# Attention scores as plain fp32 products in place of three passes over high and low halves

## The chip, the cores and the metric

The kernel runs on all 8 cores of one Trainium2 chip (two dies of four cores). There is no exchange between cores: each takes 1024 tokens of one batch entry, and its 128 context rows. The metric is device time of the slowest core in microseconds, the median of several runs. Engines are named as in the profile: PE is TensorE's matmul side, PEld its weight load, DVE is VectorE, ACT ScalarE, POOL GpSimd, SP SyncE.

## The reference, cut to what matters

x is (4, 2048, 512), the context (4, 128, 512), 16 heads of 32. Both stages work on a layer-normalised x and add their result to x.

```python
# cross attention, q = layernorm(x), k = v = context
qp = q @ w_q.T + b_q ; kp = k @ w_k.T + b_k ; vp = v @ w_v.T + b_v      # 16 heads of 32
attn = softmax(einsum('bhtd,bhsd->bhts', qh, kh) * 32 ** -0.5)
x = x + einsum('bhts,bhsd->bhtd', attn, vh) @ out_w.T + out_b
# feed-forward
x = x + tanh(layernorm(x) @ weight @ aux_weight1 @ aux_weight2 + bias)
```

## The kernel before, in words

**Tiles and stages.** A core works through four tiles t = 0 to 3 of 256 tokens. A step is written as name.t.n. For a tile PE does XT (transpose of normalised x, 2 steps), Q (queries, 4 steps of 128 features), S (scores, one step for each half of 8 heads), T (transpose of probabilities, one step for each of 8 units; where DVE transposes and a DMA moves them, for the first half of tiles 1 and 2, there is none), X (context, 2 halves), O (output projection, 2), Z (transpose for the feed-forward, 2) and F (feed-forward, 2, in the last tile 3). Ahead of tile 0 the weights arrive, w0, w1 and w2 are folded into one (W), and keys (K, KT) and values (V) are computed.

**Precision.** Dense products run in fp32r, a single-pass form of fp32. To keep precision each operand is split: ACT or another engine writes the high half (a cast to fp32r), DVE or POOL the rest as the low half (operand minus high half), and PE adds three products: high x high, low x high, high x low. The queries: `queries_high` (ACT, L505 to L513, instruction on L512) adds the bias and writes the high half, `queries_low` (DVE, L579, instruction on L581) the low half. The keys: `keys_high` (ACT, L483) and `keys_low` (DVE, L550), once. Transposes (L684, L771), the context product (L788) and the held products that keep PE busy during loading (L649) are plain fp32 already.

**A score step.** `scores` (L750) waits for the low halves of keys and queries, and for the exponentials that have the score banks free: S.t.1 waits for unit 3 of the same tile, S.t.0 for unit 7 of the tile before. Then it goes over 4 slots (2 chunks of features by 2 sub-tiles of tokens), 3 passes and 4 heads. A head has 32 features, so each matmul uses 32 rows of the array at a row position of its own, and the four heads write to four PSUM banks (0 to 3). That is 48 matmuls for a step, each with a weight load of 128 columns and 128 moving columns, and 8 steps.

**Softmax.** For each of 8 units (4 slots) of a tile: DVE takes the negated maxima (L561), ACT the exponentials with their sums in 4 instructions (L491), DVE the reciprocals (L566), POOL the product with them (L465).

**What sets the order.** Every engine follows a list written out by hand (`ORDER`), and each step waits on semaphores that count the steps of others. Nothing overtakes in a list. PSUM banks 4 to 7 go round among the other steps of PE; a step waits until the one that had its bank four steps ago has been read, and for Q that is the low half of the queries (`has_been_read`, L272).

Of the kernel before, what the change touches and what calls it, by code (L numbers as in the profile page):

```python
# [28 lines left out]
ALU = mybir.AluOpType  # L29
# [48 lines left out]
        fhi.0.2 fhi.0.3 fhi.1.0 xhi.0.0 xhi.0.1 fhi.1.1 hi.wq.1 hi.wq.3 hi.wo.0 fhi.1.2 fhi.1.3 qhi.0.0 qhi.0.1  # L78
        khi.0.0 hi.wo.2 qhi.0.2 xhi.1.0 xhi.1.1 qhi.0.3 exp.0.0 exp.0.1 qhi.1.0 qhi.1.1 exp.0.2 exp.0.3 qhi.1.2
        qhi.1.3 xhi.2.0 xhi.2.1 hi.wo.1 exp.0.4 exp.0.5 exp.0.6 exp.0.7 copy.0.1 qhi.2.0 qhi.2.1 copy.0.2 exp.1.0  # L80
        exp.1.1 exp.1.2 exp.1.3 copy.0.7 qhi.2.2 qhi.2.3 chi.0.0 chi.0.1 exp.1.4 exp.1.5 exp.1.6 exp.1.7 xhi.3.0
        xhi.3.1 zhi.0.0 copy.1.5 exp.2.0 exp.2.1 exp.2.2 exp.2.3 qhi.3.0 qhi.3.1 qhi.3.2 tanh.0.0 chi.1.0 chi.1.1
        exp.2.4 exp.2.5 qhi.3.3 exp.2.6 exp.2.7 zhi.0.1 zhi.1.0 copy.2.4 exp.3.0 exp.3.1 exp.3.2 copy.2.5 tanh.0.1
# [8 lines left out]
        hi.wv.0 flo.1.1 hi.wv.2 flo.1.2 flo.1.3 klo.0.0 qlo.0.0 qlo.0.1 qlo.0.2 xnorm.2.0 xlo.1.0 xlo.1.1 max.0.0  # L92
        max.0.1 max.0.2 max.0.3 qlo.0.3 lo.wv.2 xnorm.2.1 qlo.1.0 qlo.1.1 hi.wo.3 hi.wv.1 rec.0.0 xstat.3.0 lo.wo.3
        rec.0.1 rec.0.2 qlo.1.2 qlo.1.3 max.0.4 max.0.5 xlo.2.0 max.0.6 xlo.2.1 max.0.7 rec.0.3 rec.0.4 rec.0.5
        vals.0.0 copy.0.0 xnorm.3.0 rec.0.6 rec.0.7 qlo.2.0 qlo.2.1 max.1.0 max.1.1 copy.0.3 copy.0.4 rec.1.0
        max.1.2 max.1.3 rec.1.1 copy.0.5 copy.0.6 rec.1.2 tp.1.0 tp.1.1 rec.1.3 tp.1.2 qlo.2.2 qlo.2.3 tp.1.3
# [775 lines left out]
```

## Time and profile before

| | us |
|---|---|
| median of 3 runs (150.84 to 153.1) | 151.1 |
| span of the profiled execution, slowest core (5) | 149.0 |
| spans of its eight cores | 147.9 to 149.0 |
| what lies between that span and the median | 2.1 |
| PE busy | 141.7 |
| DVE busy | 117.9 |
| ACT busy | 90.7 |
| POOL busy | 75.4 |

The execution's own time is its span; the median of runs also covers what lies around the first and last instruction. In timeline rows the first number is the start in us from the span's start, the second the stretch from the first start to the last end; "x48" counts instructions, and brackets tell idle time of the engine just before and what ended it. In rows of groups come busy time and mean ns of one, then idle time before. Matmuls overlap: a row of matmuls that run one behind the other is longer than their spacing by the length of the last one.

### The profile page before, as it was taken

To read this page: it belongs to the slowest core of one execution; us is meant where nothing else is said; L and a number is where in the kernel's file an instruction comes from. 1 tells how busy PE (TensorE), PEld (TensorE's weight loads), DVE (VectorE), ACT (ScalarE), POOL (GpSimd) and SP (SyncE) were. 2 spreads that over 40 slices of the span, in tenths; PEclk is the share of its full clock that TensorE was granted. 3 is DMA by queue.
4 is the path that set the end of the run, shared out by engine and by line. 5 is a ranking of instruction groups with operands and counts; after the bars stand their busy time and mean duration, and the time that the engine had idled before them with its cause. 6 is when DMAs were issued, how large, how long until landed. Compare 5 with 4: busy or idle time off the path is not lost.

```text
span 149.0 us, 3445 instructions; the slowest of 8 cores (147.9 to 149.0 us)
## 1 busy us (share of the span) xinstructions
PE 141.7 (95%) x1222; PEld 119.9 (80%) x1222; DVE 117.9 (79%) x247; ACT 90.7 (61%) x342; POOL 75.4 (51%) x77
## 2 busy tenths in 40 slices
PE   7999999999999899999999999999999999999960
PEld 7977776889999889877888979888878895888860
DVE  1549799799999998999979889889668796467550
ACT  3034580652569999797965993959888856011430
POOL 1762311504992899772066550446699990071330
PEclk9999999999999999999999999999999999999996
DMA  5999999999100000002947005836020012000214
GB/s 143 179 331 307 292 346 352 308 290 298 45 4 2 4 0 0 7 0 49 202 98 218 7 2 142 185 69 244 0 75 0 3 68 75 0 0 0 75 70 141
DMA packets 8224, 17.26 MB, mean 116 GB/s; under 512 B 1040, under 2 KB 1296, under 8 KB 7952
## 3 DMA queue, kind: packets, MB, share of 16 engines
q1 hardware_dynamic: 8208, 17.05, 39.0%
q8 instruction: 10, 0.16, 0.5%
q14 instruction: 6, 0.05, 0.1%
HBM read 12.85 MB, written 4.19 MB: 114 GB/s over the span
## 4 chain that ended last, share of the span: by engine, by line
PE 71%; DMA 7%; SPq 6%; ACT 6%; DVE 5%; issue 2%; POOL 1%; DVEq 0%; ACTq 0%
PE ps L662 49%; PE ps L760 7%; DMA w_raw<-in_w 7%; PE ps L771 6%; SPq L414 5%; PE ps L788 5%; ACT probs L491 4%; PE ps L684 3%; DVE neg_max L561 1%; POOL w_lo L301 1%; DVE xn L308 1%; ACT q L512 1%; DVE xn_t L576 1%; DVE q L581 0%; SPq L403 0%
## 5 line engine op out<-in xcount | busy, mean ns | idle before, releaser
L491 ACT ACTIVATE probs<-ps,neg_max 128x128 f32<-128x128 f32 x128 | 45.1, 403 | 6.5 <-DVE neg_max L561 6.5
L465 POOL TENSOR_TENSOR probs<-probs,rden 128x512 f32<-128x512 f32 x32 | 32.8, 1046 | 15.0 <-DVE rden L566 15.0
L491 ACT ACTIVATION_READ_ACCUMULATOR probs<-ps,neg_max 128x1 f32 x128 | 31.0, 242 | 0.0
L561 DVE TENSOR_REDUCE neg_max<-ps 128x4 f32<-128x512 f32 x32 | 20.3, 677 | 0.8 <-PE ps L760 0.8
L662 PE MATMUL ps<-xn_t,wq_hi 128*128 128x256 f32 x128 | 19.7, 285 | 0.1
L662 PE MATMUL ps<-wo_hi,ctx_o 128*128 128x512 f32 x64 | 17.1, 396 | 0.4 <-ACT ctx_o L499 0.2
L662 PEld LDWEIGHTS ps<-xn_t,wq_hi 128*128 128x128 f32 x128 | 16.7, 188 | 0.6 <-DVE probs_t L392 0.3
L459 POOL TENSOR_TENSOR rstd<-ve,minus_half 128x1 f32<-128x1 f32 x8 | 4.6, 582 | 18.6 <-DVE ve L625 18.6
L662 PEld LDWEIGHTS ps<-wo_hi,ctx_o 128*128 128x128 f32 x64 | 11.6, 188 | 3.0 <-issue 0.8
L760 PEld LDWEIGHTS ps<-keys,q 32*128 32x128 f32 x384 | 11.4, 186 | 2.6 <-issue 2.6
L760 PE MATMUL ps<-keys,q 32*128 32x128 f32 x384 | 12.5, 274 | 0.5 <-ACT probs L491 0.4
L771 PE MATMUL ps<-ident,probs 128*128 128x128 f32 x96 | 12.2, 274 | 0.0
L771 PEld LDWEIGHTS ps<-ident,probs 128*128 128x128 f32 x96 | 10.8, 141 | 0.8
L344 POOL TENSOR_TENSOR x_sb<-x_sb,b_o 128x512 f32<-128x512 f32 x8 | 10.5, 1336 | 0.0
L301 POOL TENSOR_TENSOR w_lo<-w_raw,w_hi 128x512 fp32r<-128x512 f32 x5 | 6.4, 1281 | 8.0 <-ACT w_hi L296 4.7
L662 PE MATMUL ps<-xn_t,wq_lo 128*128 128x256 f32 x64 | 10.1, 279 | 0.0
L301 POOL TENSOR_TENSOR wv_lo<-wv_raw,wv_hi 128x512 fp32r<-128x512 f32 x3 | 4.0, 1328 | 10.3 <-DVE wv_hi L296 10.3
L518 ACT CAST zn_t_hi<-ps 128x512 fp32r<-128x512 f32 x6 | 3.5, 587 | 9.3 <-PE ps L684 9.2
L512 ACT ACTIVATE q<-ps,b_q 128x256 fp32r<-128x256 f32 x16 | 7.5, 535 | 2.7 <-PE ps L662 2.7
L356 POOL TENSOR_TENSOR work<-work,x_sb 128x512 f32<-128x512 f32 x4 | 5.2, 1290 | 7.7 <-ACT work L523 7.7
L523 ACT ACTIVATE work<-work 128x512 f32<-128x512 f32 (+1 forms) x9 | 5.3, 584 | 5.9 <-DVE work L595 5.9
L392 DVE COPY probs_t<-ps 128x512 f32<-128x512 f32 x13 | 8.5, 681 | 0.4 <-PE ps L771 0.3
(106 smaller groups left out, 311.4 us busy)
## 6 DMA issues: line engine op xcount, KB each, us to landing
w_raw<-in_w SPq DMA_DIRECT2D x8, 256.0 KB, 9.2
x_sb<-in_x SPq DMA_DIRECT2D x4, 512.0 KB, 11.8
passed<-probs SPq DMA_DIRECT2D x8, 256.0 KB, 4.8
probs_t<-passed SPq DMA_DIRECT2D x2, 1024.0 KB, 5.9
out_y<-work SPq DMA_DIRECT2D x7, 256.0 KB, 2.5
w_raw<-in_w_t SPq DMA_DIRECT2D x4, 256.0 KB, 7.0
wk_raw<-in_wk_t SPq DMA_DIRECT2D x4, 256.0 KB, 8.9
wq_raw<-in_wq_t SPq DMA_DIRECT2D x4, 256.0 KB, 11.8
```

The source lines that it names most:

```text
L301: eng.tensor_tensor(lo[w][:, part], raw[w][:, part], hi[w][:, part].bitcast(F32), ALU.subtract).then_inc(whole_lo[w] if w in WHOLE else w_ ...
L344: eng.tensor_tensor(x_sb[t][:, s], x_sb[t][:, s], b_o[:], ALU.add).then_inc(biased, 1)
L392: copy(dst, bank("T", t, n).rearrange("p (i b k) -> p i b k", i=SLOTS, b=BLOCKS)).then_inc(copied[n], 1)
L414: sp.dma_start(raw[w][:, int(k)], weight_in[w][int(k)]).then_inc(in_w[w][int(k)], 16)
L465: nc.gpsimd.tensor_tensor(unit(t, n), unit(t, n), by_row, ALU.mult).then_inc(norm_done, 1)
L491: last = nc.scalar.activation(unit(t, n)[:, :, i], scores, ACT.Exp, bias=neg_max[:, n, i:i + 1], accum_out=den[:, n, i:i + 1])
L512: nc.scalar.activation(q[t % 2][HI][:, c], bank("Q", t, c)[:, 0:TOK], ACT.Identity, bias=b_q[:, c:c + 1]).then_inc(q_hi, 1)
L561: nc.vector.tensor_reduce(neg_max[:, n], by_slot(ps[:, SCORE_BANKS[n % HG]]), AX.X, ALU.max, negate=True).then_inc(max_done, 1)
L662: last = nc.tensor.matmul(dst, lhs(a, k), rhs(b, k), start=(j == 0 and k == 0), stop=(j == len(passes) - 1 and k == C - 1))
L760: last = nc.tensor.matmul(by_slot(ps[:, SCORE_BANKS[h]])[:, i], q[t % 2][a][rows, CH * half + c, s * P:(s + 1) * P], keys[b][rows, CH * ha ...
L771: last = nc.tensor.transpose(by_slot(dst)[:, i], src, ident[:])
L788: last = nc.tensor.matmul(dst[HD * h:HD * (h + 1), c * TOK:(c + 1) * TOK], vals[:, f:f + HD], by_token(probs_t[half][:, :, h], c), start=T ...
```

## The change

Queries and keys are kept whole in fp32 (one tile each in place of two), the low halves and their DVE instructions go, and the score step makes one plain fp32 product for each slot and head: 16 matmuls in the program in place of 48. The ACT instructions stay, under other names (`qbias`, `kscale`), and write fp32. The score step and the reuse of the Q banks wait for ACT's result in place of DVE's. All lists keep their order; the 16 `qlo` and the one `klo` are taken out of DVE's list. The output tiles of ACT and the matmul operands are the only ones whose type changes.

```diff
-        keys = [sb(f"keys{h}", [P, C, KEYS], F32R) for h in (HI, LO)]
+        keys = sb("keys", [P, C, KEYS])
-        q = [[sb(f"q{h}{i}", [P, C, TOK], F32R) for h in (HI, LO)] for i in range(2)]
+        q = [sb(f"q{i}", [P, C, TOK]) for i in range(2)]
...
-            "Q": lambda eng, t, c: wait(eng, q_lo, C, t, c),
+            "Q": lambda eng, t, c: wait(eng, q_done, C, t, c),
...
-            def keys_high(*_):
+            def scale_keys(*_):
                 act.wait_ge(ready["KT"], 1)
-                nc.scalar.mul(keys[HI][:].rearrange("p c k -> p (c k)"), ps[:, KT_BANK], SCALE).then_inc(k_hi, 1)
+                nc.scalar.mul(keys[:].rearrange("p c k -> p (c k)"), ps[:, KT_BANK], SCALE).then_inc(keys_done, 1)
...
-                nc.scalar.activation(q[t % 2][HI][:, c], bank("Q", t, c)[:, 0:TOK], ACT.Identity,
-                                     bias=b_q[:, c:c + 1]).then_inc(q_hi, 1)
+                nc.scalar.activation(q[t % 2][:, c], bank("Q", t, c)[:, 0:TOK], ACT.Identity,
+                                     bias=b_q[:, c:c + 1]).then_inc(q_done, 1)
...
-            def keys_low(*_):
-                dve.wait_ge(k_hi, 1)
-                flat = "p c k -> p (c k)"
-                nc.vector.scalar_tensor_tensor(out=keys[LO][:].rearrange(flat), in0=ps[:, KT_BANK], scalar=SCALE,
-                                               in1=keys[HI][:].rearrange(flat).bitcast(F32), op0=ALU.mult,
-                                               op1=ALU.subtract).then_inc(k_lo, 1)
...
-            def queries_low(t, c):
-                wait(dve, q_hi, C, t, c)
-                nc.vector.scalar_tensor_tensor(out=q[t % 2][LO][:, c], in0=bank("Q", t, c)[:, 0:TOK],
-                                               scalar=b_q[:, c:c + 1], in1=q[t % 2][HI][:, c].bitcast(F32),
-                                               op0=ALU.add, op1=ALU.subtract).then_inc(q_lo, 1)
...
             def scores(t, half):
-                pe.wait_ge(k_lo, 1)
-                wait(pe, q_lo, C, t, CH * (half + 1) - 1)
+                pe.wait_ge(keys_done, 1)
+                wait(pe, q_done, C, t, CH * (half + 1) - 1)
 
                 wait(pe, exp_done, UNITS, t if half else t - 1, (half * HG - 1) % UNITS)
                 for i in range(SLOTS):
                     c, s = divmod(i, SUB)
-                    for a, b in RHS_LOW_LAST:
-                        for h in range(HG):
-                            rows = slice(HD * h, HD * (h + 1))
-                            last = nc.tensor.matmul(by_slot(ps[:, SCORE_BANKS[h]])[:, i],
-                                                    q[t % 2][a][rows, CH * half + c, s * P:(s + 1) * P],
-                                                    keys[b][rows, CH * half + c], start=((a, b) == RHS_LOW_LAST[0]),
-                                                    stop=((a, b) == RHS_LOW_LAST[-1]), tile_position=(HD * h, 0))
+                    for h in range(HG):
+                        rows = slice(HD * h, HD * (h + 1))
+                        last = nc.tensor.matmul(by_slot(ps[:, SCORE_BANKS[h]])[:, i],
+                                                q[t % 2][rows, CH * half + c, s * P:(s + 1) * P],
+                                                keys[rows, CH * half + c], start=True, stop=True,
+                                                tile_position=(HD * h, 0))
```

## Rows read from the trace of the kernel before

**Rows 1.** The page: busy time of engines, share of the span, instructions; TensorE's granted clock.

```profile
PE 141.7 (95%) x1222; PEld 119.9 (80%) x1222; DVE 117.9 (79%) x247; ACT 90.7 (61%) x342; POOL 75.4 (51%) x77
...
PEclk9999999999999999999999999999999999999996
```

**Rows 2.** The page: the chain that ended last, by line.

```profile
PE ps L662 49%; PE ps L760 7%; DMA w_raw<-in_w 7%; PE ps L771 6%; SPq L414 5%; PE ps L788 5%; ACT probs L491 4%; PE ps L684 3%; DVE neg_max L561 1%; POOL w_lo L301 1%; DVE xn L308 1%; ACT q L512 1%; DVE xn_t L576 1%; DVE q L581 0%; SPq L403 0%
```

**Rows 3.** Waits of PE: engine, line, waited for, us in total, times, longest.

```profile
PE ps L760 <- ACT probs L491: 0.4, 1, 0.4
```

**Rows 4.** Groups of instructions by form: matmuls of L760, L788, L649; DVE's low halves; ACT.

```profile
L760 PE MATMUL ps<-keys,q 32*128 32x128 f32 x384 | 12.5, 274 | 0.5 <-ACT probs L491 0.4
...
L788 PE MATMUL ps<-probs_t,vals 128*32 128x256 f32 x128 | 8.0, 383 | 0.0
...
L581 DVE SCALAR_TENSOR_TENSOR q<-ps,b_q,q 128x256 fp32r<-128x256 f32 x16 | 7.0, 477 | 1.0 <-ACT q L512 0.9
...
L392 ACT COPY probs_t<-ps 128x512 f32<-128x512 f32 x11 | 6.5, 614 | 3.6 <-PE ps L771 3.6
L649 PE MATMUL ps<-probs 128*128 128x128 f32 x30 | 6.5, 397 | 1.0 <-DVE probs L534 1.0
...
L505 ACT CAST xn_t<-ps 128x512 fp32r<-128x512 f32 x8 | 4.6, 634 | 1.2 <-PE ps L662 0.9 <-PE ps L684 0.2
...
L550 DVE SCALAR_TENSOR_TENSOR keys<-ps,keys 128x512 fp32r<-128x512 f32 x1 | 0.7, 692 | 0.3 <-ACT keys L483 0.3
```

**Rows 5.** Timeline of PE around S.0.0 and S.0.1.

```profile
41.32 1.56 PE L760 MATMUL ps<-keys,q 32*128 32x128 f32 x48
42.81 0.74 PE L662 MATMUL ps<-xn_t,wq_hi 128*128 128x256 f32 x4
...
50.24 1.56 PE L760 MATMUL ps<-keys,q 32*128 32x128 f32 x48 [0.40 <-ACT probs L491]
```

**Rows 6.** L649, held products (plain fp32) after 9 us: durations (min/median/max ns); timeline.

```profile
L649 PE MATMUL ps<-probs x6: 271/274/275, 9.2 to 12.7; 128*128 128x128 f32 x6
...
9.17 0.61 PE L649 MATMUL ps<-probs 128*128 128x128 f32 x4
```

**Rows 7.** Timeline of PE: X.0.0 whole, and its records that start before 65.75.

```profile
65.72 1.07 PE L788 MATMUL ps<-probs_t,vals 128*32 128x256 f32 x16
...
65.72 0.42 PE L788 MATMUL ps<-probs_t,vals 128*32 128x256 f32 x4
```

**Rows 8.** Timelines of DVE and ACT between Q.0.3 and S.0.1.

```profile
41.74 1.27 DVE L576 TENSOR_TENSOR xn_t<-ps,xn_t 128x512 fp32r<-128x512 f32 x2
42.94 1.28 DVE L561 TENSOR_REDUCE neg_max<-ps 128x4 f32<-128x512 f32 x2
...
41.05 1.07 ACT L505 CAST xn_t<-ps 128x512 fp32r<-128x512 f32 x2 [0.94 <-PE ps L662]
...
49.80 0.30 ACT L491 ACTIVATION_READ_ACCUMULATOR probs<-ps,neg_max 128x1 f32 x1
```

**Rows 9.** Timelines of DVE, POOL and PE around S.2.0 and T.1.4, T.1.5.

```profile
76.24 0.36 DVE L566 RECIPROCAL rden<-den 128x4 f32<-128x4 f32 x4
...
76.49 4.03 POOL L465 TENSOR_TENSOR probs<-probs,rden 128x512 f32<-128x512 f32 x4 [0.75 <-DVE rden L566]
...
78.27 1.04 PE L771 MATMUL ps<-ident,probs 128*128 128x128 f32 x8
```

**Rows 10.** Timelines of DVE, ACT and PE between Q.3.2 and S.3.0.

```profile
91.39 1.27 DVE L561 TENSOR_REDUCE neg_max<-ps 128x4 f32<-128x512 f32 x2
...
87.74 0.62 ACT L523 ACTIVATE work<-work 128x512 f32<-128x512 f32 x1
...
97.86 0.30 ACT L491 ACTIVATION_READ_ACCUMULATOR probs<-ps,neg_max 128x1 f32 x1
...
89.07 1.56 PE L760 MATMUL ps<-keys,q 32*128 32x128 f32 x48
...
98.52 1.56 PE L760 MATMUL ps<-keys,q 32*128 32x128 f32 x48
```

More of the change, by code:

```diff
@@ L77 @@
         hi.wk.3 hi.w0.1 hi.w1.2 hi.wk.0 hi.w0.3 hi.w1.3 hi.ctx.0 hi.wk.1 hi.w2.3 hi.wk.2 fhi.0.0 fhi.0.1 hi.w2.0
[L78 to L83, printed above, removed]
+        fhi.0.2 fhi.0.3 fhi.1.0 xhi.0.0 xhi.0.1 fhi.1.1 hi.wq.1 hi.wq.3 hi.wo.0 fhi.1.2 fhi.1.3 qbias.0.0 qbias.0.1
+        kscale.0.0 hi.wo.2 qbias.0.2 xhi.1.0 xhi.1.1 qbias.0.3 exp.0.0 exp.0.1 qbias.1.0 qbias.1.1 exp.0.2 exp.0.3 qbias.1.2
+        qbias.1.3 xhi.2.0 xhi.2.1 hi.wo.1 exp.0.4 exp.0.5 exp.0.6 exp.0.7 copy.0.1 qbias.2.0 qbias.2.1 copy.0.2 exp.1.0
+        exp.1.1 exp.1.2 exp.1.3 copy.0.7 qbias.2.2 qbias.2.3 chi.0.0 chi.0.1 exp.1.4 exp.1.5 exp.1.6 exp.1.7 xhi.3.0
+        xhi.3.1 zhi.0.0 copy.1.5 exp.2.0 exp.2.1 exp.2.2 exp.2.3 qbias.3.0 qbias.3.1 qbias.3.2 tanh.0.0 chi.1.0 chi.1.1
+        exp.2.4 exp.2.5 qbias.3.3 exp.2.6 exp.2.7 zhi.0.1 zhi.1.0 copy.2.4 exp.3.0 exp.3.1 exp.3.2 copy.2.5 tanh.0.1
         exp.3.3 chi.2.0 chi.2.1 copy.3.0 tanh.1.0 exp.3.4 exp.3.5 zhi.1.1 exp.3.6 exp.3.7 copy.3.2 tanh.1.1 copy.3.4
@@ L91 @@
         flo.1.0 kbias.0.0 xnorm.1.1 xnorm.1.0 hi.wq.0 lo.wq.1 lo.wq.3 lo.wq.0 xlo.0.0 xlo.0.1 xstat.2.0 hi.wv.3
[L92 to L96, printed above, removed]
+        hi.wv.0 flo.1.1 hi.wv.2 flo.1.2 flo.1.3 xnorm.2.0 xlo.1.0 xlo.1.1 max.0.0
+        max.0.1 max.0.2 max.0.3 lo.wv.2 xnorm.2.1 hi.wo.3 hi.wv.1 rec.0.0 xstat.3.0 lo.wo.3
+        rec.0.1 rec.0.2 max.0.4 max.0.5 xlo.2.0 max.0.6 xlo.2.1 max.0.7 rec.0.3 rec.0.4 rec.0.5
+        vals.0.0 copy.0.0 xnorm.3.0 rec.0.6 rec.0.7 max.1.0 max.1.1 copy.0.3 copy.0.4 rec.1.0
+        max.1.2 max.1.3 rec.1.1 copy.0.5 copy.0.6 rec.1.2 tp.1.0 tp.1.1 rec.1.3 tp.1.2 tp.1.3
         max.1.4 max.1.5 clo.0.0 clo.0.1 max.1.6 max.1.7 xnorm.3.1 res.0.0 ystat.0.0 ynorm.0.0 rec.1.4 rec.1.5
         rec.1.6 rec.1.7 xlo.3.0 xlo.3.1 res.0.1 zlo.0.0 copy.1.4 max.2.0 max.2.1 max.2.2 max.2.3 arg.0.0 rec.2.0
-        rec.2.1 ystat.0.1 copy.1.6 copy.1.7 rec.2.2 tp.2.0 rec.2.3 qlo.3.0 qlo.3.1 qlo.3.2 res2.0.0 tp.2.1 tp.2.2
-        tp.2.3 clo.1.0 max.2.4 max.2.5 clo.1.1 rec.2.4 max.2.6 max.2.7 res.1.0 ystat.1.0 ynorm.0.1 qlo.3.3 ynorm.1.0
+        rec.2.1 ystat.0.1 copy.1.6 copy.1.7 rec.2.2 tp.2.0 rec.2.3 res2.0.0 tp.2.1 tp.2.2
+        tp.2.3 clo.1.0 max.2.4 max.2.5 clo.1.1 rec.2.4 max.2.6 max.2.7 res.1.0 ystat.1.0 ynorm.0.1 ynorm.1.0
         res.1.1 rec.2.5 rec.2.6 max.3.0 max.3.1 rec.2.7 zlo.0.1 zlo.1.0 max.3.2 max.3.3 rec.3.0 ystat.1.1 rec.3.1
@@ L272, in build @@
         has_been_read = {
-            "XT": lambda eng, t, s: wait(eng, xn_lo, SUB, t, s), "Q": lambda eng, t, c: wait(eng, q_lo, C, t, c),
+            "XT": lambda eng, t, s: wait(eng, xn_lo, SUB, t, s), "Q": lambda eng, t, c: wait(eng, q_done, C, t, c),
             "O": lambda eng, t, s: wait(eng, y_done, SUB, t, s), "Z": lambda eng, t, s: wait(eng, zn_lo, SUB, t, s),
@@ L523, in tanh @@
                 nc.scalar.activation(work[:, s, cols], work[:, s, cols], ACT.Tanh).then_inc(tanh_done, 1)
-            run = {"fhi": fold_high, "khi": keys_high, "exp": exps, "chi": context_high, "xhi": xn_t_high,
-                   "qhi": queries_high, "zhi": zn_t_high, "tanh": tanh,
+            run = {"fhi": fold_high, "kscale": scale_keys, "exp": exps, "chi": context_high, "xhi": xn_t_high,
+                   "qbias": bias_queries, "zhi": zn_t_high, "tanh": tanh,
                    "hi": lambda w, k: weight_hi(act, act.copy, w, k),
@@ L633, in turn @@
                     last.then_inc(turned[n // HG], 1)
-            run = {"flo": fold_low, "kbias": bias_keys, "klo": keys_low, "vals": bias_values, "max": maxima,
-                   "rec": reciprocals, "clo": context_low, "xlo": xn_t_low, "qlo": queries_low, "zlo": zn_t_low,
+            run = {"flo": fold_low, "kbias": bias_keys, "vals": bias_values, "max": maxima,
+                   "rec": reciprocals, "clo": context_low, "xlo": xn_t_low, "zlo": zn_t_low,
                    "arg": tanh_argument, "xstat": statistics_x, "res": residual, "ystat": statistics_y,
```

6 lines of the change are left out of this document (3 added, 3 removed).

## The prediction, made before the changed kernel had run

> **What bounds the kernel now.** I read the page first. PE is busy for 141.7 of 149.0 us, DVE for 117.9, ACT for 90.7, and the granted clock stands at nine tenths or more in every slice but the last, so there is no slow clock to win back or to explain anything with [rows 1]. The chain that ended last runs through five lines of PE for 70% of the span, and the score line L760 holds 7%, which is 10 us; DVE's low half of the queries, L581, stands at 0% [rows 2]. The waits say the same from the other side: the longest wait of PE after loading is 0.4 us on the exponentials (L491) ahead of a score step [rows 3]. So PE is the bound from the folds on (some 23 us) to its last matmul (some 144 us), and what comes off PE comes off the end, unless one of the engines that feed it is too close behind. DVE is that engine's first candidate, ACT the second.
>
> **The change part by part.**
>
> *The score step on PE.* A step has 48 matmul records and takes 1.49 us from its first to the first of the next step (42.81 - 41.32) [rows 5]. The four heads sit on four row positions and run side by side, so this is 12 groups of four. Their spacing: (1.56 - 0.27) / 11 = 0.117 us, with the mean of one record, 274 ns, taken off for the last [rows 4, 5]. The rest of the 1.49 is the end of the last group and the change of array layout.
>
> After the change a step has 16 matmuls in the program. A plain fp32 product shows as two records: the 64 context products of the program stand in the trace as 128, the 15 held ones as 30 [rows 4]. So a step has 32 records, 8 groups of four in place of 12, if the heads still run side by side. What does a group cost? The trace of before has no fp32 product on row positions, so I bound it from the two nearest rows. The held products are plain fp32 with the same 128 weight columns and 128 moving columns, on the whole array, at the full clock: four records in 0.61 us with 0.274 for the last give (0.61 - 0.274) / 3 = 0.112 us each [rows 6]. The present group is 0.117. I take 0.113, next to the held products, because they have the new instruction's type and size. Four groups fewer make 4 x 0.113 = 0.45 us for a step and 3.6 us for 8 steps (0.448 to 0.468 for a step at the two ends).
>
> Do the heads still run side by side? The two records of one head come one behind the other in the program and want the same rows of the array. The context product has the same pattern on column positions: each of its heads is two records. X.0.0 takes 1.07 us for 16 records of 383 ns, and its first four start within 0.05 us (the row of 0.42 us holds four records, one of them lasts 0.38 to 0.40) [rows 4, 7]. The remaining 12 follow in (1.07 - 0.42) = 0.65 us, three groups of four at 0.22 us. Were the two records of a head in each other's way, and with them the heads behind, only neighbours would pair up, and X.0.0 would take 9 x 0.22 + 0.2 = 2.2 us. So the array runs four heads at a time although each is two records, and I carry that over to rows. This is the step of the sum that rests on an analogy.
>
> A whole fp32 product of this width now stands at two records of 0.112 us, and the three fp32r passes that it replaces at three groups of 0.117 [rows 5, 6]. The Trainium skill's page "FP8 and Floating Point Precision" (TensorE Precision Notes) speaks against the change here: it has true fp32 as four passes through the array, and four in place of three passes of one price would turn the 3.6 us from a gain into a loss. I go by the rows, and keep the rule as a rival.
>
> *Low halves on DVE.* Sixteen instructions of 477 ns and one of 692 go, 7.0 + 0.7 us of DVE's 117.9, with 1.0 us of waits for ACT ahead of them [rows 4]. None is on the chain, so this is worth nothing by itself [rows 2]; it gives slack. The cover is PE's own queue of work, and if DVE's relief were all taken by PE, nothing would be seen of it.
>
> *ACT's results in fp32.* The same 17 instructions, the same columns, a 4-byte type either way: I count 0. The nearest rows are ACT's copy to fp32 (614 ns) and its cast to fp32r (634 ns), both of 512 columns out of PSUM [rows 4]: 0.02 us apart, so not over 17 x 0.02 = 0.3 us either way, and hardly any of it on the chain.
>
> *Waits.* S now waits for ACT's result, some half a microsecond earlier than DVE's; the Q banks come free as much earlier. PE waits for neither in the trace. No wait is added, and nothing in a list moves.
>
> **What is late next.** PE gains 0.45 us at each of 8 steps only while its suppliers keep up. I went through the lists of all engines with the times of before and looked at each score step and what follows.
>
> - S.0.1 waits for exponentials of unit 3; ACT ends them at 49.80 + 0.30 = 50.10 and PE starts at 50.24, already 0.40 late [rows 5, 8]. ACT is busy without a gap from the first exponential on, and that hangs on the first maxima at 42.94, which run directly behind the two low halves of xn that begin at 41.74. Those wait for ACT's two casts, 41.05 to 42.12, which wait for PE's Q.0.3 [rows 8]. Nothing of this chain is touched. The second low half cannot start ahead of 42.12 and takes 0.6 to 0.7, so the maxima can start some 0.1 us earlier, not 0.45. S.0.0's gain is cut by 0.35 us.
> - T.1.5 wants POOL's second product of the series that starts at 76.49 (four in 4.03 us, so the second ends at 78.5). PE starts T.1.4 at 78.27 and T.1.5 some 0.44 later, at 78.71 [rows 9]. The series hangs on DVE's reciprocals, these on the statistics of O.0.0's result, and not on S.2.0 between. Slack 0.13 us against 0.45: cut by 0.32 us.
> - S.3.0 wants the exponentials of unit 7, which end at 98.16; PE starts at 98.52, so 0.36 less a handover of 0.14 (as at S.0.1) is free. Their series starts with maxima at 91.39, though S.2.1 ended at 90.6: DVE came late, since it stood behind a sum that waits for ACT's tanh (87.74), itself behind Q.3.2 [rows 10]. That too does not feel S.2.1's gain: 0.45 - 0.22 = 0.23 us is cut.
> - The other five score steps either have over 0.4 us of slack or hang on a chain that starts at the score step before and moves with it. POOL's dense stretch from 50 to 62 us would stop T.0.6 by half a microsecond, but its start hangs on DVE's statistics of x (`xstat.3.0`), and seven of the instructions that go stand ahead of it in DVE's list, 0.7 + 6 x 0.48 = 3.6 us of work [rows 4].
>
> Sum: 8 x 0.45 - (0.35 + 0.32 + 0.23) = 3.6 - 0.9 = 2.7 us. The span becomes 149.0 - 2.7 = 146.3 us, and with the same 2.1 us around it the median 148.4 us, 1.8% less. A measurement of this kernel can tell about 2% from no change, that is 3.0 us, so my forecast lies just inside "no change".
>
> **The rivals.**
>
> *Nothing is cut (a full gain).* The three cuts are sums of small slacks; if DVE's 7.7 us of relief moves the feeding chains more than I see, PE keeps the whole 3.6 us, or 3.7 at the upper price, and a few tenths of its old waits go too: 147.3 us. For it: DVE is busy for 79% of the span [rows 1]. Against it: each of the three chains passes through a start that PE itself sets. Chance 0.34 for anything above 3.0 us.
>
> *Row positions hold the heads back (the other side).* If matmuls must start in program order and the two records of a head cannot overlap, only neighbours pair up: record 2 of a head with record 1 of the next. Then 16 heads take 17 group times in place of 12, 5 x 0.113 = 0.57 us more for a step, 4.5 us for 8: 155.6 us, slower by 3%. The place is every score step, and it decides from the first on: a step above 1.49 us is this rival. All in single file would be 32 x 0.112 + 0.15 = 3.7 us for a step and 169 us. For it: the present order puts the four heads directly behind one another, which two records of one row position would break. Against it: the context product [rows 7]. Chance 0.08. The Trainium skill's page "TensorE: Matmul & The Clock Gate" (The mechanism) states the premise, that matmuls start and end strictly in program order.
>
> *Four passes at the price of three fp32r ones.* 16 groups at 0.113 in place of 12 give 3.6 us more: 154.7 us. The held products speak against it [rows 6]. Chance 0.02. This is how the four passes named above would come out.
>
> *The feeders cut more.* ACT is hardly relieved, and it sets S.0.1, S.1.0 and S.1.1 by turns; if two more steps lose their gain, 0.9 us go: 149.3 us. It falls within 2% like the forecast.
>
> **How the numbers follow.** The forecast with its near neighbour of more cut holds 0.56, the full gain 0.34, the two slower cases 0.10. Faster by over 2% (below 148.1) is the second, slower by over 2% the third. The predicted time is 148.4. Range: the full gain with old waits gone reaches 147.1, the larger cuts with half a microsecond for the scatter of the runs reach 150.0; what lies outside is the slower tenth and a few in a hundred below.
>
> **What would show it.** In the changed profile a score step should have 32 records and take 1.04 us to the next step (1.02 to 1.05); PE busy should fall by 3 to 4 us and DVE by 7.7, with L581 and L550 gone. PE's wait for L491 at S.0.1 should grow from 0.40 to about 0.75 us, and small waits should appear at T.1.5 and S.3.0. S.3.1, at 109.77 now, should start about 2.2 us earlier. A score step over 1.49 us would make the analogy with the context product wrong; one of 1.04 with a span still below 145.6 would make the cuts wrong.

## The result and the profile after

The changed kernel took 148.63 us (median of 4 runs, 147.94 to 149.24), the kernel before 151.12 beside it; ratio 0.9838, 95% interval 0.9802 to 0.9874. That is 2.5 us or 1.6% less, inside the forecast's range and 0.2 us from the 148.4 forecast. A second timing of the same kernel gave 0.9835 (0.9809 to 0.9862). A few executions of some kernels below had a die at a lower granted clock and took up to 11% longer; the ratios leave them out.

The page after: busy time of engines, then the chain that ended last, by engine and by line (line numbers have shifted: L746 is the score matmul, L649 the dense products, L554 the maxima, L757 the transposes of probabilities, L569 the low half of xn).

```profile
span 147.4 us, 3172 instructions; the slowest of 8 cores (145.2 to 147.4 us)
...
PE 137.5 (93%) x1094; PEld 115.4 (78%) x1094; DVE 110.0 (75%) x230; ACT 90.3 (61%) x342; POOL 75.9 (51%) x77
...
PE 62%; ACT 9%; DMA 8%; DVE 7%; SPq 6%; POOL 3%; issue 2%; DVEq 0%; ACTq 0%
PE ps L649 46%; DMA w_raw<-in_w 8%; ACT probs L491 7%; PE ps L757 6%; SPq L414 5%; PE ps L774 4%; PE ps L746 4%; PE ps L671 2%; POOL probs L465 2%; DVE neg_max L554 2%; POOL w_lo L301 1%; DVE ctx_o L563 1%; DVE xn_t L569 1%; ACT q L512 0%; DVE probs L618 0%
```

PE lost 128 records and 4.2 us of busy time (3 to 4 had been forecast), DVE 17 instructions and 7.9 us, ACT no instruction and 0.4 us [rows 1]. The score line went from 7% to 4% of the chain, and POOL, ACT and DVE now have more of it, where PE waits for them [rows 2].

The groups of the score matmuls and of ACT's queries after the change, by line, and last ACT's queries in the kernel before:

```profile
L746 PE MATMUL ps<-keys,q 32*128 32x128 f32 x256 | 9.4, 282 | 1.1 <-ACT probs L491 0.9
...
L512 ACT ACTIVATE q<-ps,b_q 128x256 f32<-128x256 f32 x16 | 7.5, 536 | 2.6 <-PE ps L649 2.6
...
L512 ACT ACTIVATE q<-ps,b_q 128x256 fp32r<-128x256 f32 x16 | 7.5, 535 | 2.7 <-PE ps L662 2.7
```

256 records for the 128 products of the program: two each. ACT's instruction costs the same in fp32 (536 ns) as it did in fp32r (535), so the 0 for it was right.

PE's timeline around S.0.0 and S.0.1:

```profile
42.00 1.17 PE L746 MATMUL ps<-keys,q 32*128 32x128 f32 x32
43.10 0.74 PE L649 MATMUL ps<-xn_t,wq_hi 128*128 128x256 f32 x4
...
50.83 0.61 PE L746 MATMUL ps<-keys,q 32*128 32x128 f32 x12 [0.92 <-ACT probs L491]
```

A step takes 43.10 - 42.00 = 1.10 us from its first record to the next step's, where it took 1.49 [rows 5] and 1.04 had been forecast. PE's wait for the exponentials at S.0.1 grew from 0.40 to 0.92 us, where 0.75 had been forecast. The rest comes from a wait that the prediction had put at nothing ("PE waits for neither"). From the kernel before: PE's loads of weights that waited for a low half of the queries, the eight matmuls at the change from Q.1.1 to Q.1.2, and the low half of Q.0.3 on DVE; last the same eight matmuls after the change:

```profile
L662 PEld LDWEIGHTS ps<-xn_t,wq_hi 128*128 128x128 f32 x128 | 16.7, 188 | 0.6 <-DVE probs_t L392 0.3 <-DVE q L581 0.2
...
45.28 1.33 PE L662 MATMUL ps<-xn_t,wq_hi 128*128 128x256 f32 x8
...
45.34 0.47 DVE L581 SCALAR_TENSOR_TENSOR q<-ps,b_q,q 128x256 fp32r<-128x256 f32 x1
...
45.57 1.10 PE L649 MATMUL ps<-xn_t,wq_hi 128*128 128x256 f32 x8
```

Q.1.2 takes the bank of Q.0.3, and this was free only when DVE had made its low half, at 45.34 + 0.47 = 45.81 us. PE lost 0.23 us there. After the change it doesn't, comes to S.0.1 that much earlier, and waits that much longer for the same exponentials, so the end does not move by it.

The two other waits that the forecast named are there as well, T.1.5 for POOL and S.3.0 behind Z.0.1:

```profile
77.34 0.60 PE L757 MATMUL ps<-ident,probs 128*128 128x128 f32 x4
78.12 0.63 PE L757 MATMUL ps<-ident,probs 128*128 128x128 f32 x4 [0.18 <-POOL probs L465]
...
96.99 0.60 PE L671 MATMUL ps<-ident,work 128*128 128x128 f32 x4
97.67 1.17 PE L746 MATMUL ps<-keys,q 32*128 32x128 f32 x32
```

T.1.5 starts 0.78 us after T.1.4, where it was 0.44; S.3.0 starts 0.68 us after Z.0.1, where it was 0.53.

**A cleaner ruler.** The span after is only 1.6 us below that of before, the median 2.5 us. The loads at the start end a little differently in each execution: S.0.0 begins at 41.32 in the one profile and 42.00 in the other [rows 5]. This is why the span came out at 147.4 and not at the 146.3 forecast: 0.7 us of the difference lie ahead of the first score step. So I place each step of the lists in the trace by counting records, take its start from that of S.0.0, and then the median over the eight cores. The table shows how much earlier than in the kernel before a step starts, in us (a minus is later); the last column is PE's last product, 101.2 us after S.0.0 in the kernel before. The kernels of the other lines follow in the next section.

| kernel | S.0.1 | S.1.0 | S.1.1 | S.2.0 | T.1.5 | S.2.1 | S.3.0 | S.3.1 | last |
|---|---|---|---|---|---|---|---|---|---|
| after the change | 0.08 | 0.45 | 0.83 | 1.21 | 1.25 | 1.29 | 1.51 | 1.88 | 2.27 |
| low halves kept | 0.03 | 0.26 | 0.56 | 0.76 | 0.79 | 0.83 | 1.04 | 1.42 | 1.81 |
| high three times | 0.00 | -0.01 | -0.01 | 0.00 | 0.00 | 0.00 | 0.00 | 0.01 | -0.03 |
| one pass | 0.08 | 0.75 | 1.64 | 2.33 | 2.17 | 2.22 | 2.44 | 2.91 | 3.35 |
| fp32 twice | -0.52 | -1.04 | -1.56 | -2.07 | -2.58 | -2.59 | -3.09 | -3.60 | -5.61 |
| heads outside | -1.24 | -2.48 | -3.72 | -5.54 | -6.80 | -6.82 | -8.02 | -9.27 | -10.51 |
| after, again | 0.08 | 0.45 | 0.83 | 1.22 | 1.25 | 1.30 | 1.51 | 1.90 | 2.29 |
| two moves | 0.37 | 0.74 | 1.11 | 1.49 | 1.53 | 1.57 | 1.95 | 2.35 | 2.73 |
| two moves, again | 0.37 | 0.74 | 1.11 | 1.49 | 1.53 | 1.56 | 1.95 | 2.33 | 2.72 |
| third move, first way | 0.36 | 0.75 | 1.12 | 1.51 | 1.21 | 1.23 | 1.61 | 2.01 | 2.40 |
| third move, second way | 0.37 | 0.74 | 1.11 | 1.49 | 1.70 | 1.71 | 2.09 | 2.49 | 2.88 |

Two executions of the changed kernel agree within 0.02 us. Each of its 8 steps yields 0.39 us, 3.1 in all; 0.31 is lost at S.0.1, 0.35 at T.1.5 (1.60 at T.1.4, 1.25 here; F.0.0 then regains 0.07), and at S.3.0 0.17; 2.3 are left. S.3.1 starts 1.88 us earlier, where 2.2 had been forecast.

### The profile page after: what moved, and what is told of

It reads as the page before. It is cut to its first block, busy times and chain, and to the rows that moved or that the text cites. A ratio compares the mean times of both kernels' runs of the same rounds, so it can differ in the third digit from the quotient of the medians.

```text
span 147.4 us, 3172 instructions; the slowest of 8 cores (145.2 to 147.4 us)
## 1 busy us (share of the span) xinstructions
PE 137.5 (93%) x1094; PEld 115.4 (78%) x1094; DVE 110.0 (75%) x230; ACT 90.3 (61%) x342; POOL 75.9 (51%) x77
## 4 chain that ended last, share of the span: by engine, by line
PE 62%; ACT 9%; DMA 8%; DVE 7%; SPq 6%; POOL 3%; issue 2%; DVEq 0%; ACTq 0%
PE ps L649 46%; DMA w_raw<-in_w 8%; ACT probs L491 7%; PE ps L757 6%; SPq L414 5%; PE ps L774 4%; PE ps L746 4%; PE ps L671 2%; POOL probs L465 2%; DVE neg_max L554 2%; POOL w_lo L301 1%; DVE ctx_o L563 1%; DVE xn_t L569 1%; ACT q L512 0%; DVE probs L618 0%
## 5 line engine op out<-in xcount | busy, mean ns | idle before, releaser
L554 DVE TENSOR_REDUCE neg_max<-ps 128x4 f32<-128x512 f32 x32 | 20.3, 676 | 3.1 <-PE ps L746 3.1
L649 PE MATMUL ps<-xn_t,wq_hi 128*128 128x256 f32 x128 | 19.4, 284 | 0.1
L649 PE MATMUL ps<-wo_hi,ctx_o 128*128 128x512 f32 x64 | 17.1, 396 | 0.4 <-ACT ctx_o L499 0.2
L649 PEld LDWEIGHTS ps<-xn_t,wq_hi 128*128 128x128 f32 x128 | 16.5, 188 | 0.6 <-DVE probs_t L392 0.3
L649 PEld LDWEIGHTS ps<-wo_hi,ctx_o 128*128 128x128 f32 x64 | 11.6, 188 | 3.0 <-issue 0.8
L757 PE MATMUL ps<-ident,probs 128*128 128x128 f32 x96 | 12.4, 274 | 0.2 <-POOL probs L465 0.2
L757 PEld LDWEIGHTS ps<-ident,probs 128*128 128x128 f32 x96 | 10.8, 141 | 1.3 <-DVE x_sb L601 0.4
L746 PEld LDWEIGHTS ps<-keys,q 32*128 32x128 f32 x256 | 8.0, 186 | 3.3 <-issue 3.3
L746 PE MATMUL ps<-keys,q 32*128 32x128 f32 x256 | 9.4, 282 | 1.1 <-ACT probs L491 0.9
L649 PE MATMUL ps<-xn_t,wq_lo 128*128 128x256 f32 x64 | 10.1, 278 | 0.0
L512 ACT ACTIVATE q<-ps,b_q 128x256 f32<-128x256 f32 x16 | 7.5, 536 | 2.6 <-PE ps L649 2.6
L392 ACT COPY probs_t<-ps 128x512 f32<-128x512 f32 x11 | 6.5, 614 | 3.9 <-PE ps L757 3.9
```

The lines of the kernel that those rows point to most:

```text
L392: copy(dst, bank("T", t, n).rearrange("p (i b k) -> p i b k", i=SLOTS, b=BLOCKS)).then_inc(copied[n], 1)
L512: nc.scalar.activation(q[t % 2][:, c], bank("Q", t, c)[:, 0:TOK], ACT.Identity, bias=b_q[:, c:c + 1]).then_inc(q_done, 1)
L554: nc.vector.tensor_reduce(neg_max[:, n], by_slot(ps[:, SCORE_BANKS[n % HG]]), AX.X, ALU.max, negate=True).then_inc(max_done, 1)
L649: last = nc.tensor.matmul(dst, lhs(a, k), rhs(b, k), start=(j == 0 and k == 0), stop=(j == len(passes) - 1 and k == C - 1))
L746: last = nc.tensor.matmul(by_slot(ps[:, SCORE_BANKS[h]])[:, i], q[t % 2][rows, CH * half + c, s * P:(s + 1) * P], keys[rows, CH * half + c ...
L757: last = nc.tensor.transpose(by_slot(dst)[:, i], src, ident[:])
```

## The experiments

**Does DVE's relief pay? From both sides.** First, the changed score step, but DVE still makes the low halves that nothing reads:

```diff
-                pe.wait_ge(k_lo, 1)
-                wait(pe, q_lo, C, t, CH * (half + 1) - 1)
+                pe.wait_ge(k_hi, 1)
+                wait(pe, q_hi, C, t, CH * (half + 1) - 1)
...
+                                                q[t % 2][HI][rows, CH * half + c, s * P:(s + 1) * P],
+                                                keys[HI][rows, CH * half + c], start=True, stop=True,
```

> The changed kernel's score step (16 plain fp32 products), but DVE still makes the 17 low halves, which nothing reads, and the Q banks are again kept until the low half has been taken. Theory (all of the gain comes off PE, DVE's relief is slack): as the changed kernel, 148.6 us, at most 0.3 more (148.5 to 148.9). Rival (DVE's 7.7 us of relief moved the chains that feed PE and so paid for part of the gain): a third or more of the 2.5 us comes back, 149.5 us or above. In the trace a score step should take 1.10 us, as after the change.

Measured: 149.72 us against 151.55, ratio 0.9877 (0.9857 to 0.9897). The time lies in the range of the rival (149.5 or above) and not in mine. In the table 1.81 us are left of 2.27, so a fifth of the gain, 0.46 us, hangs on the low halves being gone; that is less than the rival's third. PE's timeline, then DVE's and POOL's:

```profile
51.08 1.17 PE L760 MATMUL ps<-keys,q 32*128 32x128 f32 x32 [0.39 <-ACT probs L491]
52.32 1.23 PE L663 MATMUL ps<-wv_hi,ctx_t_hi 128*128 128x512 f32 x4
...
59.37 1.17 PE L760 MATMUL ps<-keys,q 32*128 32x128 f32 x32
60.47 2.28 PE L771 MATMUL ps<-ident,probs 128*128 128x128 f32 x16
...
68.48 1.07 PE L788 MATMUL ps<-probs_t,vals 128*32 128x256 f32 x16
...
51.81 0.84 DVE L582 SCALAR_TENSOR_TENSOR q<-ps,b_q,q 128x256 fp32r<-128x256 f32 x2
...
67.95 0.87 DVE L582 SCALAR_TENSOR_TENSOR q<-ps,b_q,q 128x256 fp32r<-128x256 f32 x2
...
57.77 5.21 POOL L465 TENSOR_TENSOR probs<-probs,rden 128x512 f32<-128x512 f32 x5
```

A score step is 1.10 us where nothing waits behind it, as after the change (60.47 - 59.37). The 0.46 us go in four places, by the steps' starts against those of the changed kernel. S.0.1 starts 0.05 us later. V.0.0 behind it loses 0.13: it takes the bank of Q.1.2, and starts at 52.32 (1.24 us behind S.0.1, not 1.10), while DVE is at the low halves of Q.1.2 and Q.1.3 from 51.81 on. T.0.3 to T.0.6, 16 transposes, stretch over 2.28 us, since T.0.6 waits for POOL's product, whose series starts 1.3 us later than in the changed kernel. That is the stop at T.0.6 that the prediction named as avoided by the DVE instructions that go, and here they had not gone; it costs 0.31 us, but Q.2.2 behind it waited in the changed kernel too, and only 0.07 is left. The largest part is X.0.1, 0.17 us late: it takes the bank of Q.2.2, and starts at 68.48, behind the first of the two low halves that DVE begins at 67.95. So most of it is banks that a low half keeps, and the load on DVE only a smaller part.

Second, the old amount of work on PE, and DVE relieved:

```diff
-                    for a, b in RHS_LOW_LAST:
+                    for j in range(3):
                         for h in range(HG):
                             rows = slice(HD * h, HD * (h + 1))
...
-                                                    q[t % 2][a][rows, CH * half + c, s * P:(s + 1) * P],
-                                                    keys[b][rows, CH * half + c], start=((a, b) == RHS_LOW_LAST[0]),
+                                                    q[t % 2][rows, CH * half + c, s * P:(s + 1) * P],
+                                                    keys[rows, CH * half + c], start=(j == 0), stop=(j == 2),
```

> Three fp32r passes for each slot and head as before (48 records a step), but all of the high halves, and no low halves are made: the scores lack the two products with a low half. Theory: PE's work is that of the kernel before, so the time is 151.0 us (150.7 to 151.2) though DVE is relieved by 7.7 us. Rival (relief pays): 149.5 to 150.3 us. Step 1.49 us.

Measured: 151.51 against 151.55, ratio 1.0003 (0.9986 to 1.0020); no step of the table moves by over 0.03 us. This kernel leaves out the two products with a low half and computes wrong scores; the amount of work on PE is what it is for. Between the steps of the table Q.1.3 starts 0.23 us earlier than before, since no low half keeps its bank, and S.0.1's wait takes all of it back. Relief of DVE by itself is worth nothing, as long as PE is as slow as before. Both hold: the slack was idle before the change and worth 0.46 us after it.

**Do more and fewer groups cost what the sum says?** One pass of the high halves (16 records), and each fp32 product twice (64 records):

```diff
+        keys = sb("keys", [P, C, KEYS], F32R)
+        q = [sb(f"q{i}", [P, C, TOK], F32R) for i in range(2)]
```

> One fp32r pass of the high halves only (16 records, 4 groups a step), no low halves: the scores lack the two products with a low half. Step 0.60 us = 1.49 - 8 x 0.112, so 7.1 us less on PE. Theory (the feeders cut what is gained at S.0.1, T.1.5 and S.3.0, and now at S.1.0 too, since the exponentials end there 0.4 us ahead of PE): my sum over the lists gives S.0.1 -0.8, S.1.0 -0.4, S.1.1 -0.15, T.1.5 -0.8, S.3.0 -0.7, so 4.3 us of 7.1 are left: 146.8 us (146.3 to 147.3). Rival (no cuts, PE alone sets the time): 144.0 us.

Measured: 148.41 against 151.55, ratio 0.9790 (0.9773 to 0.9807), 3.1 to 3.2 us of the 7.1 that PE sheds, far from my 146.8. The step is 0.60 us, as expected. The cuts are real, and larger than I summed. Up to S.3.0 my terms gave a gain of 6 x 0.89 - 2.85 = 2.5 us and the trace has 2.44, but that they agree is luck. S.0.1 lost the 0.8 expected; S.1.0 0.2, T.1.5 0.5 and S.3.0 0.25, less than expected, and S.1.1 nothing; in their place X.0.1 lost 0.15, Z.0.0 0.5 and O.1.1 0.4, which my sum did not have. From S.3.0 on some 0.9 us more go that I had not found: 0.4 in F.0.1, 0.25 at O.2.0 and 0.2 at T.3.5 with T.3.6. PE's waits by line (those for L569 lie in Q.1.0 and at Z.0.0), and the wait in F.0.1:

```profile
PE ps L746 <- ACT probs L491: 1.1, 2, 0.9
...
PE ps L671 <- DVE xn_t L569: 0.5, 1, 0.5
PE ps L649 <- DVE xn_t L569: 0.4, 1, 0.4
...
100.09 1.20 PE L649 MATMUL ps<-wf_hi,zn_t_lo 128*128 128x512 f32 x4 [0.16 <-DVE zn_t_lo L574]
```

```diff
+                    for j in range(2):
+                        for h in range(HG):
...
+                                                    keys[rows, CH * half + c], start=(j == 0), stop=(j == 1),
```

> Each fp32 score product is made twice into the same place (64 records, 16 groups a step): the scores are doubled. If a group of four records costs 0.112 us on row positions, a step goes from 1.10 to 2.00 us, 7.2 us more for 8 steps than the changed kernel, which is 155.8; the cuts at T.1.5 and S.3.0 vanish, since PE is then late there itself, so 155.1 us is left (154.6 to 155.7). If two records of one row position held the others back, a step would be far above 2.0 us.

Measured: 156.53 against 151.55, ratio 1.0321 (1.0295 to 1.0347), about 5 us more where I had 4.0. The steps behave: each is 0.51 to 0.52 us longer than before, so 2.00 us, as expected. PE's timeline of one step, the first 48 of its 64 records:

```profile
43.52 1.62 PE L747 MATMUL ps<-keys,q 32*128 32x128 f32 x48
```

Against 32 records in 1.17 us, four groups more take 0.45 us, 0.112 each. With that the changed step is read: seven spacings in 1.17 - 0.27 = 0.90 us, six of 0.112 and a first one of 0.23. The steps make 8 x 0.51 = 4.1 us of the 5.6 in the table; the other 1.5 us come after S.3.1, 0.3 at Z.1.1 and 1.2 at T.3.5 and T.3.6, and are another matter. DVE's timeline on the slowest core:

```profile
117.69 0.69 DVE L554 TENSOR_REDUCE neg_max<-ps 128x4 f32<-128x512 f32 x1 [0.69 <-PE ps L747]
119.63 1.35 DVE L338 TENSOR_SCALAR work<-x_sb,mv,rstd 128x512 f32<-128x512 f32 x1 [1.25 <-DMA out_y<-work]
120.90 0.68 DVE L554 TENSOR_REDUCE neg_max<-ps 128x4 f32<-128x512 f32 x1
```

A normalisation that must wait until its tile has been stored stands between two maxima. It waits 1.25 us for the store, the maxima behind it with it, and so the exponentials and T.3.5, 1.1 us late. It also takes 1.35 us, where five others of the same line take 0.54. That the store is what holds it is read from this trace and not tried by a move.

**Do two records of one row position hold the others back?** The loops turned round, eight records of a position in a row:

```diff
-                for i in range(SLOTS):
-                    c, s = divmod(i, SUB)
-                    for h in range(HG):
+                for h in range(HG):
+                    for i in range(SLOTS):
+                        c, s = divmod(i, SUB)
```

> The changed kernel with the loops of a score step turned round: head outside, slot inside, so that eight records of one row position stand one behind the other, where it was two. The same 32 records and the same result. Theory A (each row position takes its own records in turn, and the program may run some way ahead for the others, as two records a head showed): how far ahead is open; if eight records is not too far, a step stays at 1.10 us and the time at 148.6. Theory B (a position runs ahead only by the two records seen so far): little overlaps, a step goes towards 32 x 0.112 = 3.6 us, 20 us more in 8 steps, some 169 us. Anything between tells how far the array looks ahead.

Measured: 163.67 against 151.32, ratio 1.0812 (1.0776 to 1.0848). PE's timeline:

```profile
41.63 2.82 PE L746 MATMUL ps<-keys,q 32*128 32x128 f32 x32
44.37 0.74 PE L649 MATMUL ps<-xn_t,wq_hi 128*128 128x256 f32 x4
```

A step takes 2.74 us: neither 1.10 (all side by side) nor 3.6 (single file). So heads pass one another while few records of one position stand together, and only in part when eight do. The program's order of heads inside the slot is what makes 1.10 us possible. The starts of the first records show it, in the changed kernel (eight records) and with the loops turned round (nine):

```profile
42.00 0.50 PE L746 MATMUL ps<-keys,q 32*128 32x128 f32 x8
...
41.63 1.04 PE L746 MATMUL ps<-keys,q 32*128 32x128 f32 x9
```

In the changed kernel the first eight start in two groups of four. With the loops turned round the first four start one by one, 0.11 to 0.21 us apart, though two of them are one product; so records of one position do not start together, and a group of four must be one record of each head, started ahead of the program's order. In all, the 32 records of every such step, on all eight cores, start at 23 different times, nine of them in pairs. That is what comes out if each head ends five record times behind the head before it (8 + 3 x 5 = 23), with its first record ahead of the last three of that head. This last is my reading of the counts; the trace does not name the heads, and one order more does not settle how far a position can run ahead.

The order is not all of the time. In these executions the granted clock fell on some cores, in this trace on four of the eight, right behind a score step; here core 3, the slowest:

```profile
72.65:75.40 2.75, 2.75 (x36) 1.00 0.00 1
75.50:78.90 3.40, 3.40 (x22) 0.50 0.97 213
```

The columns are the stretch, PE's busy time, its records, the granted clock, and two of DMA. The clock stood at 1.00 (2.4 GHz) through S.1.1 and at 0.50 (1.2 GHz) behind it, and X.0.1 in it took 1.87 us for 16 records in place of 1.07. On the four cores without a fall PE's last product came 12.2 us later than in the changed kernel, counted from S.0.0, and on core 3, which had two falls, 15.1. The changed kernel's profile has no such fall ahead of its last microseconds. The table's line is a median over both kinds of core, so its numbers from S.2.0 on are mixed with the clock.

**Are the cuts where the forecast put them?** Two moves in DVE's list for S.0.1 and S.3.0:

```diff
-flo.1.3 xnorm.2.0 xlo.1.0 xlo.1.1 max.0.0
+flo.1.3 xnorm.2.0 xlo.1.0 max.0.0 xlo.1.1
...
-rec.2.3 res2.0.0 tp.2.1 tp.2.2 tp.2.3 clo.1.0
+rec.2.3 tp.2.1 tp.2.2 tp.2.3 res2.0.0 clo.1.0
```

> The changed kernel as it is, timed beside the two reordered ones. From the first score step to PE's last product 2.3 us less than before; ratio 0.983 to 0.986.

> The changed kernel with two moves in DVE's list: the first maxima of tile 0 ahead of the second low half of xn (the chain that cut S.0.1's gain), and tile 0's last sum behind three transposes (the chain that cut S.3.0's). Theory (the cuts sit where the lists put them): S.0.1 starts 0.3 us earlier against S.0.0, S.3.0 another 0.15, and PE's last product 0.45 us earlier than in the changed kernel; ratio to before 0.003 lower. Rival (the cuts only move on to the next wait): no change.

Measured beside each other: changed kernel 0.9835 (0.9809 to 0.9862), two moves 0.9821 (0.9797 to 0.9846), so the difference is too small for the timings. The table has it: S.0.1 starts 0.29 us earlier, S.3.0 another 0.15, the last product 0.44. Both sizes are those expected. PE's timeline with two moves around S.0.0, and at S.0.1:

```profile
44.41 1.21 PE L649 MATMUL ps<-xn_t,wq_hi 128*128 128x256 f32 x8 [0.27 <-DVE xn_t L569]
...
49.23 1.04 PE L671 MATMUL ps<-ident,xn 128*128 128x128 f32 x8
50.36 1.17 PE L746 MATMUL ps<-keys,q 32*128 32x128 f32 x32
```

The wait at S.0.1 is all but gone (0.92 us before the moves), but only 0.29 us of it is gain. The low half of xn that was moved back is wanted by Q.1.0, which now waits for it, and PE's steps from Q.1.1 on start 0.54 us later than in the changed kernel. This costs nothing, as S.0.1 would have waited in any case; the same move would not pay where the exponentials come earlier.

**The third cut**, tried by giving POOL its reciprocals ahead of the normalisation (added to the two moves):

```diff
-res.0.0 ystat.0.0 ynorm.0.0 rec.1.4 rec.1.5
+res.0.0 ystat.0.0 rec.1.4 rec.1.5 ynorm.0.0
```

> As the one with two moves, and two reciprocals of tile 1 ahead of tile 0's second normalisation on DVE, in a gap in which DVE waits for POOL, so that POOL's products for T.1.4 and T.1.5 start 0.7 us earlier. Theory: the last of the three cuts (0.32 us) goes too, 0.8 us in all against the changed kernel, ratio to before 0.005 lower. Rival: no change, or POOL's earlier products hold up its rstd steps.

Measured: ratio 0.9850 (0.9827 to 0.9872), and 0.3 us lost in the table against two moves, where I had expected a gain. DVE's and POOL's timelines:

```profile
74.86 1.25 DVE L338 TENSOR_SCALAR work<-x_sb,mv,rstd 128x512 f32<-128x512 f32 x1 [0.52 <-POOL rstd L459]
...
74.80 4.22 POOL L465 TENSOR_TENSOR probs<-probs,rden 128x512 f32<-128x512 f32 x4
```

POOL's products started 0.06 us ahead of DVE's normalisation, which took 1.25 us where the changed kernel has 0.55. Z.0.0, which needs its result, lost 0.4 us, and T.1.5 still 0.27. To keep the two apart, the products went ahead of POOL's rstd step:

```diff
# DVE
-xnorm.3.1 res.0.0 ystat.0.0 ynorm.0.0 rec.1.4 rec.1.5
+xnorm.3.1 rec.1.4 rec.1.5 res.0.0 ystat.0.0 ynorm.0.0
# POOL
-yrstd.0.0 norm.1.4 norm.1.5
+norm.1.4 norm.1.5 yrstd.0.0
```

> The changed kernel with the two moves on DVE, and for the third cut another way round than before: the two reciprocals go ahead of tile 0's first residual on DVE, and POOL makes its products for T.1.4 and T.1.5 ahead of its rstd step, so that no product runs beside the normalisation on DVE. Theory (the third reordering failed since POOL's product and DVE's normalisation ran at the same time, 1.25 us in place of 0.55 for the latter): the normalisation takes 0.55 us, T.1.5 follows T.1.4 without a wait, and the stretch from the first score step to PE's last product is 0.35 us shorter than with two moves; ratio to before 0.979 to 0.981. Rival (T.1.5's wait passes to Z.0.0 whatever is moved): no gain over two moves.

> The kernel with two moves once more, beside the one above: ratio to before 0.982, 2.7 us less than before from the first score step to PE's last product.

```profile
73.58 2.04 POOL L465 TENSOR_TENSOR probs<-probs,rden 128x512 f32<-128x512 f32 x2 [4.92 <-DVE rden L559]
75.58 0.56 POOL L459 TENSOR_TENSOR rstd<-ve,minus_half 128x1 f32<-128x1 f32 x1
...
76.17 0.55 DVE L338 TENSOR_SCALAR work<-x_sb,mv,rstd 128x512 f32<-128x512 f32 x1 [0.86 <-POOL rstd L459]
...
78.07 1.28 PE L757 MATMUL ps<-ident,probs 128*128 128x128 f32 x8
...
77.96 0.68 DVE L601 TENSOR_TENSOR x_sb<-ps,x_sb 128x512 f32<-128x512 f32 x1
...
78.70 0.66 PE L757 MATMUL ps<-ident,probs 128*128 128x128 f32 x4
```

The normalisation is back at 0.55 us. T.1.4 and T.1.5 together take 1.28 us, not the 1.04 of an undisturbed pair [rows 9]: half of the cut is gone (0.15 us of the 0.35 expected), and the rest has passed to another wait. The trace names it: T.1.5 takes the bank that held O.0.1's result, and DVE's residual reads this until 77.96 + 0.68 = 78.64 us. T.1.5 starts at 78.70, 0.06 us behind it on every core, and so it does with the third move made the first way; POOL's product had been there for 3 us. In the changed kernel T.1.5 starts 0.30 us behind the residual and 0.15 behind POOL's product. No kernel with the residual moved was run. Measured 148.56 against 151.66, ratio 0.9788 (0.9775 to 0.9801), and two moves in the same session 0.9803 (0.9783 to 0.9823). The two intervals overlap, so it is the table and not the timing that shows the 0.15 us. This version is the fastest of those that compute the whole scores, 0.6 us from S.0.0 to the last product ahead of the changed kernel.

## Why the prediction was right, and where its steps missed

- *PE is the bound, and what leaves PE leaves the end, less three cuts.* Right. With PE's work as before the end did not move; with it changed, every later score step did.
- *Two records a product, a group of 0.113 us.* Right: 256 records, and 0.112 us by the doubled products.
- *Heads side by side, by analogy with the context product.* Right for two records a head. The rival of held-back heads (155.6 us) would have shown a step above 1.49 us, and the step is 1.10. Its premise was that matmuls start strictly in program order, as the Trainium skill's page "TensorE: Matmul & The Clock Gate" (The mechanism) has it; the starts of records under the turned loops do not fit that. But side by side is no general rule: with eight records together the step is 2.74.
- *A step shortens by 0.45 us.* Mis-sized: 0.39, as it takes 1.10 and not 1.04. I took four groups off the old length and left its first spacing as it was. But an fp32 step opens more slowly. The first eight records of a step, before and after:

```profile
41.32 0.44 PE L760 MATMUL ps<-keys,q 32*128 32x128 f32 x8
...
42.00 0.50 PE L746 MATMUL ps<-keys,q 32*128 32x128 f32 x8
```

With 0.27 us off for the last record the first spacing is 0.17 us before and 0.23 after, and these 0.06 us are what is missing. Over 8 steps that is 0.5 us less gain. The same rows show that a group of fp32r costs (1.56 - 0.44) / 10 = 0.112 us, and not the 0.117 of the prediction, which had the first spacing in its mean; so the price of a group is the same before and after.
- *Four passes at the price of three.* Out, as the step is 1.10 us. The rows also show why three fp32r passes lose here. A dense fp32r matmul of 256 moving columns follows the one before it after (0.63 - 0.28) / 3 = 0.117 us, one of 128 columns after 0.112: half the columns save next to nothing.

```profile
43.68 0.63 PE L649 MATMUL ps<-xn_t,wq_lo 128*128 128x256 f32 x4
```

An fp32 record takes 0.112 us at 128 columns and 0.22 at 256 (the context product, on column positions [rows 7]). So for 128 columns it is 3 x 0.112 = 0.34 against 2 x 0.112 = 0.22 us, and for 256 columns, by an estimate from these rows, 3 x 0.117 = 0.35 against 2 x 0.22 = 0.44: there the split would win, which no run tried. The Trainium skill's page "FP8 and Floating Point Precision" (TensorE Precision Notes) has true fp32 as four passes through the array. The estimate at 256 columns agrees (0.44 is near four times 0.117), and the rows at 128 columns give two and not four (0.22 to 0.112).
- *PE waits for no low half.* Missed: 0.23 us at Q.1.2. It made S.0.1's wait 0.92 us in place of 0.75 and left the end as it was.
- *The cut at S.0.1, 0.35.* 0.31 measured. At T.1.5 0.32 forecast, 0.35 measured. At S.3.0 0.23 forecast, 0.17 measured. Sum 0.90 against 0.83, and 0.07 came back at F.0.0. The two moves took away nearly all of the first (0.29) and of the third (0.15), so their causes are shown and not only argued. The second went by half, 0.15, when POOL's product came earlier, and then stood on a bank that the prediction had not looked at.
- *DVE's relief is worth nothing by itself.* Right with PE as it was, and it was right that the T.0.6 stop goes away because of it. My later expectation for the kernel with low halves kept forgot that sentence, and the banks: 0.46 us of the gain need the low halves gone.
- *The sum.* 3.6 - 0.9 = 2.7 forecast; 3.1 - 0.8 = 2.3 in the trace from S.0.0, 2.5 in the median of runs. That the level came within 0.2 us of 148.4 is in part luck: the sum was 0.4 us too large by the trace, and half of that was covered by the scatter of runs (147.94 to 149.24).

## What to carry to other kernels

When one engine is the bound and others run close behind, price the saved instructions first, then walk the lists and ask at each saving what the engine waits for next and whether that chain began before the saving or after it: only the second kind moves along. Three slacks of 0.1 to 0.2 us took a quarter of the gain here, and the same walk told which two entries to move to get half of it back. Look also for the opposite, a wait that a saving removes only to lengthen the next one. Splitting a small product into several cheap-looking passes is not cheaper than the full-precision one if a record of each takes the same time, as here at 128 moving columns; compare by the spacing of records, at your own width.

## What the runs showed of the hardware

- Plain fp32 products of 32 rows and 128 by 128 columns on four row positions: 0.112 us for a group of four records, the same as an fp32r group of that width, so three fp32r passes cost half as much again as one fp32 product. The first spacing of such a step is 0.23 us, that of an fp32r step 0.17.
- An fp32r matmul spaced 0.112 us with 128 moving columns (row positions) and 0.117 with 256 (whole array).
- The order of records decides how far row positions overlap: 1.10 us for a step with two together, 2.74 with eight. With eight together the granted clock fell to 0.50 behind a score step on four of eight cores, and PE's last product came up to 2.9 us later there than on the others.
- A normalisation on DVE (128x512, fp32, SBUF to SBUF) took 0.55 us alone and 1.25 us when a POOL product had started just ahead of it. The Trainium skill's page "SBUF — State Buffer" (Who interferes with whom) says that such a DVE instruction and POOL contend for one pair of ports, and that the one that comes first blocks the other; the rows agree that DVE, which came 0.06 us later, was held up. But it was not held for the whole of POOL's product and then run: that product ended at 74.80 + 1.04 = 75.84 us, and the normalisation at 74.86 + 1.25 = 76.11, 0.27 us behind it and not 0.55.

```profile
74.80 1.04 POOL L465 TENSOR_TENSOR probs<-probs,rden 128x512 f32<-128x512 f32 x1
```
